# Marks of the picks with tiles innermost, the last unit's picks added ahead of its shared part, and three small moves

## The edit

Four things change.
1. `onehot` becomes `picked`, stored with the tiles innermost; the count reads it without a stride, and everything else sees it through a rearranged view under the old name.
2. For the last unit the weighted picks are added first and the shared part last, tile by tile, with the shared products split over the two halves of PSUM, two tiles in each.
3. In a body of the scan the second gate follows chunk 4, and the moments of the unit before follow chunk 13. `silu_x` waits for the reads of its buffer and no more for the gate.
4. Between the scan and the groups the last quarter of the gate/up weights is loaded ahead of the first half of the down weights, the last unit's gates move ahead of two small VectorE steps, and its output projection moves ahead of the transposes of the unit before.

```diff
-            onehot = msb("onehot", [P, TOPK, MAXT, NE], BF16)
+            picked = msb("picked", [P, TOPK, NE, MAXT], BF16)
+            onehot = picked[:].rearrange("p k e j -> p k j e")
...
-                return u in EARLY or shared_chunk(u) < added_chunk(u)
+                return u in EARLY or u < UNITS - 1 and shared_chunk(u) < added_chunk(u)
...
-                sp.wait_ge(s_cm, UNITS * NPAIR - 2)
-                weights_in(WD[:, 0:NE // 2, :], downT[:, 0:NE // 2, :], s_dw)
                 sp.wait_ge(s_scan, UNITS * NCH - 2)
                 gate_up_quarter(0)
                 sp.wait_ge(s_sum, UNITS * NCH - 4)
                 gate_up_quarter(3)
                 sp.wait_ge(s_scan, UNITS * NCH)
                 gate_up_quarter(1)
+                sp.wait_ge(s_cm, UNITS * NPAIR - 2)
+                weights_in(WD[:, 0:NE // 2, :], downT[:, 0:NE // 2, :], s_dw)
...
-                                          weights[:], onehot[:, k, 0:T, es].rearrange("p j e -> p e j"),
+                                          weights[:], picked[:, k, es, 0:T],
...
+                    last_unit = n == UNITS - 1
                     for j in range(TPU):
+                        if last_unit and j == TPU // 2:
+                            pe.wait_ge(s_ev, o)
+                        to = PY[(o + last_unit * (2 * j // TPU)) % 2]
...
-                transposed2(last - 1)
                 tokens_T(0)
                 out_proj(last)
+                transposed2(last - 1)
...
                     if f > 1:
-                        act.wait_ge(s_yg, NH * (f - 1))
+                        act.wait_ge(s_bx, (f - 1) * NCH)
+                        act.wait_ge(s_sum, (f - 2) * NCH + NH)
...
                     gate(u - 1, 0)
-                    gate(u - 1, 1)
                     x2_moments(u - 2)
...
-                    for k in range(4, ROUTE_CHUNK):
+                    chunk(u, 4)
+                    gate(u - 1, 1)
+                    for k in range(5, ROUTE_CHUNK):
                         chunk(u, k)
...
-                    for k in range(10, 13):
+                    for k in range(10, 14):
                         chunk(u, k)
                     out_moments(u - 1)
-                    for k in range(13, 16):
+                    for k in range(14, 16):
                         chunk(u, k)
...
+                        total = SH[:, v * TPU + j, :]
                         for k in range(TOPK):
-                            total = SH[:, v * TPU + j, :]
-                            dve.scalar_tensor_tensor(out=total, in0=rows[v % 2][:, j, k, :],
-                                                     scalar=WT[:, v * TPU + j, k:k + 1], in1=total,
-                                                     op0=ALU.mult, op1=ALU.add).then_inc(s_acc, 1)
+                            row, weight = rows[v % 2][:, j, k, :], WT[:, v * TPU + j, k:k + 1]
+                            if k == 0:
+                                t = dve.tensor_scalar(total, row, weight, None, ALU.mult)
+                            else:
+                                t = dve.scalar_tensor_tensor(out=total, in0=row, scalar=weight, in1=total,
+                                                             op0=ALU.mult, op1=ALU.add)
+                            t.then_inc(s_acc, 1)
                             dve.wait_ge(s_acc, v * TOPK + j * TOPK + k + 1)
-                        t = dve.bn_stats(fst[:, j, :], SH[:, v * TPU + j, :])
+
+                def add_last_shared():
+
+                    v, o = UNITS - 1, output_of_shared(UNITS - 1)
+                    dve.wait_ge(s_fmv, UNITS - 1)
+                    for j in range(TPU):
+                        total = SH[:, v * TPU + j, :]
+                        half = 2 * j // TPU
+                        dve.wait_ge(s_y, o + 1 + half)
+                        dve.tensor_tensor(total, total, PY[(o + half) % 2][:, j * P:(j + 1) * P], ALU.add).then_inc(s_ev, 1)
+                        dve.wait_ge(s_ev, o + 1 + j)
+                        t = dve.bn_stats(fst[:, j, :], total)
...
-                            finish_moments(i) if i < UNITS - 1 else add_last()
+                            finish_moments(i) if i < UNITS - 1 else add_last_shared()
...
+                    if c == finished_chunk(UNITS - 1):
+                        add_last()
...
                 x2_moments(last - 1)
+                gate(last, 0)
+                gate(last, 1)
                 last_bias(nng, nrs, nnm, s_nng, s_nrs, s_nnm, last - 1)
                 last_keep(last - 2)
-                gate(last, 0)
-                gate(last, 1)
...
-                    if NEARLY < n <= UNITS and mm == 2:
+                    if NEARLY < n < UNITS and mm == 2:
                         add_shared(n - 1)
```

More of the change, by code:

```diff
@@ L967, in shared_down @@
                         pe.wait_ge(s_ev, o - 1)
+                    last_unit = n == UNITS - 1
                     for j in range(TPU):
+                        if last_unit and j == TPU // 2:
+                            pe.wait_ge(s_ev, o)
+                        to = PY[(o + last_unit * (2 * j // TPU)) % 2]
                         for mm in range(HST):
-                            t = pe.matmul(PY[o % 2][:, j * P:(j + 1) * P], hsb[n % 2][:, mm, j * P:(j + 1) * P], sdw[:, mm, :],
+                            t = pe.matmul(to[:, j * P:(j + 1) * P], hsb[n % 2][:, mm, j * P:(j + 1) * P], sdw[:, mm, :],
                                           start=mm == 0, stop=mm == HST - 1)
-                    t.then_inc(s_y, 1)
+                        if last_unit and j == TPU // 2 - 1 or j == TPU - 1:
+                            t.then_inc(s_y, 1)
                 def tokens_T(g):
@@ L1921, in add_last @@
                     v = UNITS - 1
-                    assert FINISHED[-1] == v and shared_first(v)
-                    dve.wait_ge(s_ev, output_of_shared(SHARED.index(v)) + 1)
-                    dve.wait_ge(s_fmv, UNITS - 1)
+                    assert FINISHED[-1] == v and not shared_first(v)
                     for j in range(TPU):
```

## The computation

```python
x = x + layernorm(mamba(layernorm(x)))      # x: 32 x 256 tokens x 128
x = x + layernorm(moe(layernorm(x)))

def mamba(x):                               # inner width 256, 16 states
    x_inner, z = split(x @ W_in.T)
    x_conv = silu(causal_conv4(x_inner))
    delta, B, C = split(x_conv @ W_x.T)
    delta = softplus(delta @ W_dt.T + b_dt)
    for t in range(256):                    # for each channel d and state s
        state = exp(delta_t * A) * state + B_t * x_t
        y_t = sum_s(state * C_t) + x_t * D
    return (y * silu(z)) @ W_out.T

def moe(x):                                 # 8192 tokens, 32 experts of width 128
    scores = softmax(x @ router_w.T + router_bias)
    topk_scores, topk_idx = top_k(scores, 4); topk_scores /= topk_scores.sum()
    picked = sum_k topk_scores[k] * expert[topk_idx[k]](x)
    shared = (silu(x @ sgate_w.T) * (x @ sup_w.T)) @ sdown_w.T
    return picked + shared
```

## Baseline

| what | value |
|---|---|
| median of 3 runs | 1594.22 us |
| the profiled execution | 1590.73 us, span 1588.9 us |
| PE busy | 1422.8 us (90%) |
| DVE busy | 1311.1 us (83%) |
| POOL busy | 1174.9 us (74%) |
| ACT busy | 889.9 us (56%) |
| L775, a broadcast matmul, 512 columns bf16 | x512, mean 397 ns |
| L1430, the product with C on POOL | x127, mean 4533 ns |
| L1524, gathers on POOL | x256, mean 958 ns |
| granted clock | 0.966 of full speed |

### One profiled run, no edit

The page is one execution under the profiler, slowest core; times in us unless marked ns, Lnnn a source line. Parts: engine busy times, 40 slices in busy tenths (PEclk is TensorE's granted clock), DMA queues, the critical chain, the costliest instruction groups (busy, mean ns, idle before and its releaser), DMA issues.

```text
span 1588.9 us, 19882 instructions
## 1 busy us (share of the span) xinstructions
PE 1422.8 (90%) x5560; PEld 809.2 (51%) x5560; DVE 1311.1 (83%) x1948; ACT 889.9 (56%) x1624; POOL 1174.9 (74%) x775
## 2 busy tenths in 40 slices
PE   5988988989988989898898898779999999999995
PEld 2333434444443334343343433238789989966663
DVE  7999999999999999999999989984654455556766
ACT  5647658667567375674866735437454444422444
POOL 1667667676676569898898985887777777777773
PEclk9999999999999899999999988999999999999998
DMA  6322423424324323342222322268767777743432
GB/s 203 107 86 102 138 89 119 135 72 143 120 83 152 109 87 125 119 137 98 97 98 88 111 78 65 91 242 259 211 200 199 199 196 201 199 104 79 111 108 69
DMA packets 172792, 207.80 MB, mean 131 GB/s; under 512 B 17682, under 2 KB 137234, under 8 KB 163730
## 3 DMA queue, kind: packets, MB, share of 16 engines
q1 hardware_dynamic: 154290, 169.28, 33.8%
q0 software_dynamic: 16384, 33.59, 7.5%
q10 hardware_dynamic: 2016, 3.67, 0.8%
HBM read 129.40 MB, written 77.07 MB: 130 GB/s over the span
## 4 chain that ended last, share of the span: by engine, by line
PE 43%; DVE 16%; ACT 16%; issue 14%; POOL 8%; DMA 1%; SPq 1%; DVEq 0%; ACTq 0%; POOLq 0%
ACT ARENA L1216 7%; PE Y L794 6%; DVE RB L1586 6%; PE RB L994 5%; POOL ARENA L1430 5%; PE RB L1018 5%; PE PAB L994 4%; DVE ARENA L1592 4%; PE RB L970 3%; PE PAB L725 3%; PE Y L1007 2%; PE Y L983 2%; POOL xs_scratch L384 2%; PE RB L958 2%; PE RB L960 2%
## 5 line engine op out<-in xcount | busy, mean ns | idle before, releaser
L1430 POOL TENSOR_TENSOR ARENA<-ARENA 128x2048 f32<-128x2048 f32 x127 | 575.6, 4533 | 161.3 <-DVE ARENA L1592 159.8
L1592 DVE TENSOR_TENSOR_SCAN ARENA<-ARENA,RB 128x1024 f32<-128x1024 f32 x256 | 585.4, 2287 | 9.7 <-DVE RB L1586 0.9
L794 PE MATMUL Y<-ARENA,idf 128*128 128x512 f32 x1024 | 504.6, 616 | 14.2 <-POOL ARENA L1430 13.8
L1216 ACT ACTIVATE ARENA<-dl,Aneg 128x510 f32<-128x510 f32 x512 | 337.3, 709 | 190.1 <-DVE ARENA L1592 189.2
L1586 DVE TENSOR_TENSOR RB<-xc,RB 128x1024 f32<-128x1024 f32 x256 | 309.7, 1210 | 2.8 <-PE RB L775 2.7
L1524 POOL DMA_INDIRECT rows<-ys_scratch,IDX x256 | 245.2, 958 | 86.7 <-issue 80.3
L794 PEld LDWEIGHTS Y<-ARENA,idf 128*128 128x128 f32 x1024 | 198.0, 197 | 196.2 <-issue 151.2
L775 PE MATMUL RB<-bcs,selb 96*128 96x512 bf16 x512 | 160.8, 397 | 106.8 <-DVE ARENA L1592 102.9
L384 POOL DMA_INDIRECT xs_scratch<-stage,IDX x144 | 142.5, 990 | 61.3 <-issue 35.4
L775 PEld LDWEIGHTS RB<-bcs,selb 96*128 96x128 bf16 x512 | 41.1, 100 | 282.5 <-DVE ARENA L1592 188.2
L384 POOL DMA_INDIRECT xs_scratch<-hsb,IDX x112 | 111.6, 996 | 34.2 <-issue 34.2
(11 more groups left out here) (183 smaller groups left out, 1940.2 us busy)
## 6 DMA issues: line engine op xcount, KB each, us to landing
ARENA<-c_scratch SPq DMA_DIRECT2D x64, 1024.0 KB, 5.0
xs_scratch<-zrow SPq DMA_DIRECT2D x88, 256.0 KB, 6.6
xg<-xs_scratch SPq DMA_DIRECT2D x88, 256.0 KB
ys_scratch<-yo SPq DMA_DIRECT2D x88, 256.0 KB
xn_scratch<-xn SPq DMA_DIRECT2D x16, 256.0 KB, 2.4
xn2T_scratch<-xn2T SPq DMA_DIRECT2D x16, 256.0 KB, 2.1
ARENA<-in_gate_upT SPq DMA_DIRECT2D x4, 1024.0 KB, 11.8
rows<-ys_scratch,IDX POOLq DMA_INDIRECT x256, 2.5
```

The lines of the kernel that those rows point to most:

```text
L794: t = pe.matmul(Y[h][:], idf[:], state[k % H_RING][:, i * UT:(i + 1) * UT], start=False, stop=p == NPAIR - 1 and i == NP2 - 1)
L1216: t = act.activation(a[:, i, :, 1:SEQ], dl[:, u % 2, h, :, 1:SEQ], ACT.Exp, scale=Aneg[:, h, n:n + 1])
L1430: pool.tensor_tensor(state_pair[p % (H_RING // NH)], state_pair[p % (H_RING // NH)], Cq[n % CQ_RING][:, at_c:at_c + CW].unsqueeze(1).to_br ...
L1592: dve.tensor_tensor_scan(state[k % H_RING], decay[k % A_RING], RB[k % 2][:], 0.0, ALU.mult, ALU.add).then_inc(s_scan, 1)
```

## Timing with the edit

Change in run time: +0.5%.

The changed kernel takes 1600.94 us (median of 5 runs, 1600.17 to 1604.92) against 1593.79 us before (5 runs, 1591.06 to 1595.6): ratio 1.005, 95% interval 1.0038 to 1.0063. It is 7.1 us slower. The profiled execution after has a span of 1598.5 us.

A forecast was written before the change was run, and what follows sets the result against it. VectorE was taken to bound most scan bodies and the tail, GpSimd bodies 9 to 13, TensorE the groups. Terms: 8 + 4.4 + 5 + 1.5 - 1 - 1.5 = 16.4 us, so 1578 us, range 1571 to 1587 us.

The forecast's parts named there:

- the count's price is its stride: Count's matmuls, read without stride, take a quarter to a half of the time; TensorE saves about 5 us in the third part.
- 4.4 us from VectorE's wait for the count in the scan: In the scan, the count without its stride ends VectorE's wait of 4.4 us.
- 8 us from the moments' wait: Scan: moments one chunk later remove the wait for `raw`, 10.3 us in 13 bodies; some ten bound by VectorE give 8 us.
- 1.5 us from the new order between the stages: At the stage boundary the 1.22 us wait for the weights goes; with the earlier projection some 1.5 us gained.
- 1.5 us lost in the tail: Last unit's picks: each tile gets one more dependent addition of about 0.38 us, 1.5 us lost.
- 1 us given back to GpSimd's gathers: After the scan GpSimd's scatters and gathers don't get shorter; unit 14's picks have little slack behind them, 1 us may be lost.
- The other side: Slower, about 1600 us, if count's price isn't its stride, strided marks double VectorE's routing picks, `raw` wait moves; slower 0.03.

## Afterwards

### Why the prediction was wrong

Forecast were 1578 us and 90% for faster; 1600.94 us were measured.

**The main cause, left out of the sum: who writes the marks pays for their stride.** The change stores the marks of the picks with the tiles innermost, so that the matmuls that count them read without a stride. The prediction had these matmuls cheaper and put nothing in the sum for the instructions that write the marks or read them on VectorE. Storing the marks with the tiles innermost made the reader on TensorE cheap and every writer dear. With this layout alone put into the kernel before, it took 1601.11 us against 1594.25 us; with this layout alone undone in the changed kernel, 1593.9 us. The largest term is in two instructions: with the layout kept and VectorE's two marks of the last part written in the order in which they are stored, the kernel took 1594.61 us. As changed, the longer of them took 7.19 us instead of 1.75 us in the middle of the groups, where TensorE needs VectorE for every group, and TensorE idled 4.50 us behind it. Its next eight matmuls then took 3.34 instead of 1.89 us, at a granted clock of 0.50 (the lower level, 1.2 GHz); in the kernel with the two marks in the order of storage the idle time was 0.41 us and the clock stayed at 1.00. Together the groups lost 6.4 us there.

The whole account of the layout, by the traces: 6.4 us lost to the long mark, 3.6 us won by the counts after what the short mark takes from them, 0.9 us lost to the products that read the marks, and 4.0 us lost in the scan. That is 7.7 us, where the medians have 7.0. Turning the two marks alone brings the kernel level because the counts' gain then pays for the scan's loss, which stays.

The Trainium skill, in SBUF — State Buffer, section "SBUF: two separate sides", states that SBUF has lines of 16 bytes, that accesses within a line run at full bandwidth and that each one that crosses to a new line pays. The trace agrees in direction on every engine that touches the marks: VectorE's and ScalarE's step from one element to the next is 48 bytes after the change, TensorE's was 64 bytes before it, and VectorE's 7.19 us for 1536 elements are 4.7 ns each against 1.1 ns when adjacent. The profile before showed the price of such a step on the reading side; it should have been asked of the other side of the same diff.

**That the count's price is its stride: right, and on TensorE worth what was said.** A matmul over 384 columns fell from 0.82 to 0.326 us, over 256 columns from 0.61 to 0.272 us. That is 0.40 and 0.45 of the time before, where a quarter to a half was expected. For the 16 matmuls in the groups this is 5.4 us, where 5 were forecast. Only 3.6 us of it reached the groups, as the count now waits for the short mark, 2.51 instead of 0.69 us.

**4.4 us from VectorE's wait for the count in the scan: the wait went, the time didn't.** In the first of the two routings in the scan VectorE no longer waits 2.04 us for the count. Its next step, on 32 elements, comes earlier and so meets GpSimd's product; it took 2.92 instead of 0.85 us and ended within 0.1 us of GpSimd's instruction. The Trainium skill, in SBUF — State Buffer, section "Who interferes with whom", states that VectorE and GpSimd share a pair of ports as an exclusive lock, that whichever issues first has it for the whole instruction while the other blocks, and that on VectorE's side this concerns instructions in a mode that uses two ports, or with two inputs in SBUF. The four steps of this kind in the traces before and after end 0.06 us after GpSimd's product each, which agrees; but one of them began 0.4 us before that product, so that the order of the starts doesn't settle it, and that this step, which has one input, runs in a mode of two ports is shown by no run here. On top come 2 x 1.09 us for reading the marks with a stride. Between the changed kernel and the same one with the old marks, the bodies with the two routings differ by 2.1 and 1.9 us, in favour of the old marks.

**8 us from the moments' wait: half of it came, and it was given back.** The change takes the moments of the output projection (`raw`) one chunk later in each unit's body, so that VectorE doesn't wait for it. Where VectorE bounds, the later moments gained 0.7 us a body, some 4.6 us by body 8, as its waits for `raw` of 0.6 to 0.9 us there had said. The prediction took ten bodies at the mean of 0.8 us. Waits lay in bodies 2 to 14, and as it had itself given 9 to 13 to GpSimd, only eight were left; body 14 was another such, so there were seven, with 4.8 us of waits, as the longest, 1.3 and 1.5 us, lay where GpSimd bounds. From body 9 on VectorE's waits for the sum of states and for the projection, 9.5 us from 590 to 930 us, turned into waits for GpSimd's residual, 10.8 instead of 1.9 us, and two more bodies behind that stretch had such a wait as well. And the end of the scan, which the prediction didn't look at, took time back, 2.7 us from the last scan to the first group with these moves alone and 2.4 us in the changed kernel: GpSimd waits 2.8 us for a factor that the later moments deliver, with the last product of the scan behind it. These moves alone gave 1592.8 us against 1594.25 us, a ratio between 0.9983 and 1.0002, so that no gain is shown.

**1.5 us from the new order between the stages: right in size, then lost.** With that order alone the first group's matmuls came 1.5 us sooner after the last scan and its copy 1.0 us, and the second group had lost 0.8 us of it again, held by the wait of the logits for their buffer's store; the kernel took 1593.07 us against 1594.25 us. In the full change the late last product hides even this.

**1.5 us lost in the tail: right, a little less.** From the first of the last unit's picks to its last statistics it was 7.1 us before (1575.83 to 1582.93) and 8.1 us after (1584.36 to 1592.48): four more dependent additions, 1.0 us.

**1 us given back to GpSimd's gathers: not seen.** What each kernel was behind at group 60 it was behind by at the last picks, within 0.1 us (8.5 us in the changed one). But none of those timed was ahead of the kernel before there, so no run puts this term to the test.

**The other side.** The sentence on how it could end slower named the strided marks on VectorE and the moved wait, and 1600 us, which is what came; but it made that hang on the count's price not being the stride's, which is false, and looked only at the products that read the marks and not at the instructions that write them. Its 1600 us came in the main by another way, so the match of the number is luck; and the chance given was 3%. A layout can be the right cure for its reader and still cost more at its writers.

**What stays open.** Between the 9th and the 11th group three kernels with the old marks lose 1.6 us against the trace of the kernel before, with the same instructions. Their granted clock is 0.50 for some 3 us right behind the first count, where TensorE was busy throughout by its records and the kernel before had 1.00. This accounts for the time; why the one trace was spared wasn't found out. With the looser wait of ScalarE and the two moves in the scan's bodies always made together, their shares aren't separated. Why ScalarE's and VectorE's marks in the order of storage stay dearer (1.12 and 3.02 us) than the old ones (0.63 and 1.75 us) wasn't separated either: they now read their inputs with a step, and write in short runs.

### What to carry to other kernels

When a layout is turned for one reader, list every instruction that writes or reads the tile, and price each at the rate that the profile shows for a strided access; a gain on one engine is eaten up if a dearer write lies on the chain that this engine waits for. Write the tile in the order in which it is stored, and let the inputs take the stride: here this turned a loss of 7.1 us into none (1594.61 us, beside 1593.96 us for the kernel before). And when a wait is removed in a body of a loop, look at the bodies that another engine bounds and at the last one: the wait may only change its name, or come back where the next stage waits for it.

### What the runs showed of the hardware that had not been expected

- A step of 48 bytes between bf16 elements costs a writer on both engines about four times: VectorE 7.19 instead of 1.75 us for 1536 elements, ScalarE 2.55 instead of 0.63 us for 512. As a read on VectorE it costs less, 2.85 instead of 1.76 us for 1536 elements, and a step of 64 bytes as the moving data of a matmul 0.82 instead of 0.326 us for 384 columns.
- A VectorE instruction on 32 elements took 0.85 to 4.95 us in four cases and ended 0.06 us after GpSimd's product of 4.5 us beside it each time; with the new layout alone it once took 0.21 us, done before that product began. VectorE's own product over 2048 elements before the groups took 2.29 us when GpSimd's was over, and 3.40 us when GpSimd's ran until 1062.41 us and VectorE's began at 1061.17 us.
- Time lost to a wait on TensorE can be more than the wait. After 4.50 us of idle time the granted clock was 0.50 from 1117 to 1120 us, and eight matmuls took 3.34 instead of 1.89 us. With the layout alone it was the same, 3.39 us after 4.67 us of idle time.
- The clock also fell with TensorE busy by its records: behind the first strided count, eight matmuls in 3.6 us, it was 0.50 for some 3 us in three of the four traces with the old marks, and the eight matmuls of the next group took 2.28 to 2.58 us instead of 1.89.
